# A state-space stage re-tiled: 128 channels of one state per tile, decay from dt directly, states summed by identity matmuls, the next turn prepared in the tile loop

**Trace summary.** One profiled execution on the slowest core, in us unless ns is written; L12 is line 12 of the kernel. 1 busy time (PEld: TensorE's weight loads), 2 busy tenths in 40 slices (PEclk: granted clock), 3 DMA queues, 4 the chain that ended last, 5 costly groups with the idle time before them and its releaser, 6 DMA issues. The chain is left out here.

```text
span 2528.2 us, 29504 instructions
## 1 busy us (share of the span) xinstructions
PE 1917.3 (76%) x9252; PEld 1481.6 (59%) x9252; DVE 1253.9 (50%) x2697; ACT 714.7 (28%) x1290; POOL 735.5 (29%) x627
## 2 busy tenths in 40 slices
PE   5887777679915979797936898897628988349994
PEld 3554555579903868686823757666516656337773
DVE  1224444554447878787844654645344444361112
ACT  0112111246602434343414243442102212002331
POOL 0005424324406212121210220211007666412330
PEclk9558888879956989898967889988558879658997
DMA  3003000021131000000010000000023223301112
GB/s 64 0 0 123 26 7 7 7 71 55 50 101 52 1 0 0 0 0 0 0 49 1 1 0 0 0 0 3 2 60 113 77 91 98 39 21 30 37 37 78
DMA packets 72184, 82.21 MB, mean 33 GB/s; under 512 B 28056, under 2 KB 54766, under 8 KB 71855
## 3 DMA queue, kind: packets, MB, share of 16 engines
q1 hardware_dynamic: 63412, 64.93, 9.2%
q0 software_dynamic: 6912, 15.34, 2.0%
q10 hardware_dynamic: 1787, 1.02, 0.2%
HBM read 69.53 MB, written 11.75 MB: 32 GB/s over the span
## 5 line engine op out<-in xcount | busy, mean ns | idle before, releaser
L1802 POOL TENSOR_TENSOR product_lo<-product,product_hi 128x456 fp32r<-128x456 f32 x96 | 115.6, 1205 | 357.9 <-ACT product_hi L1928 357.9
L532 POOL TENSOR_TENSOR kblock<-qkT,c_mask 128x228 f32<-128x228 f32 (+1 forms) x128 | 108.4, 885 | 338.2 <-DVE qkT L2300 234.1
L143 POOL TENSOR_TENSOR norm_rstd<-norm_var_eps,minus_half 114x4 f32<-114x4 f32 x35 | 38.6, 1103 | 499.3 <-DVE norm_var_eps L131 499.0
L2018 DVE TENSOR_TENSOR_SCAN state<-decay,drive 128x456 f32<-128x456 f32 x96 | 160.8, 1675 | 8.7
L615 DVE TENSOR_REDUCE negmax<-psum 114x6 f32<-114x684 f32 x96 | 83.5, 870 | 148.4 <-PE psum L556 148.4
L574 PEld LDWEIGHTS psum<-vals,probsT 114*114 114x114 f32 x1152 | 129.4, 187 | 19.5 <-issue 7.8
L574 PE MATMUL psum<-vals,probsT 114*114 114x17 f32 (+1 forms) x1152 | 132.0, 259 | 11.1 <-ACT probsT L606 7.9
L597 ACT ACTIVATE probs<-probs 114x684 f32<-114x684 f32 x96 | 74.0, 771 | 211.3 <-DVE probs L619 211.3
L1934 ACT ACTIVATE decay<-psum,decay_rate 128x452 f32<-128x452 f32 x96 | 61.2, 637 | 221.9 <-PE psum L1871 221.9
L556 PE MATMUL psum<-kblock,qkT 128*114 128x228 f32 (+2 forms) x384 | 101.0, 409 | 9.9 <-POOL kblock L532 5.0
L541 PE MATMUL psum<-c_ident 128*114 128x384 f32 x256 | 100.3, 515 | 0.0
(11 more groups left out here) (498 smaller groups left out, 5038.9 us busy)
## 6 DMA issues: line engine op xcount, KB each, us to landing
mix_staged<-i_w_dram SPq DMA_DIRECT2D x32, 288.0 KB, 3.0
plane_raw<-b_w_dram SPq DMA_DIRECT2D x16, 384.0 KB
mix_staged<-i_w_dram SPq DMA_DIRECT2D x16, 384.0 KB, 5.5
back<-rows_out SPq DMA_DIRECT2D x16, 342.0 KB
plane_raw<-b_w_dram SPq DMA_DIRECT2D x8, 576.0 KB
mixed<-i_w_dram SPq DMA_DIRECT2D x16, 288.0 KB
mixed<-i_w_dram SPq DMA_DIRECT2D x8, 384.0 KB
mix_staged<-i_w_dram SPq DMA_DIRECT2D x16, 192.0 KB, 3.4
```

The costliest lines, as they stand in the source:

```text
L532: ins = pool.tensor_tensor(att.kblock[:, b, c, :, :], kT[:, c, cols(b)].unsqueeze(1).to_broadcast(shape), att.mask[:, :].unsqueeze(2).to_b ...
L1802: pool.tensor_tensor(product_lo[:, j % 2, :], product[:, j % 2, :], product_hi[:, j % 2, :].bitcast(F32), ALU.subtract).then_inc(s["produc ...
L2018: v.tensor_tensor_scan(state[:, :], decay[:, k, :], drive[:, :], 0.0, ALU.mult, ALU.add)
```

**Starting point.**

| | before |
|---|---|
| median of 3 runs | 2533.06 us |
| profiled execution, its own time | 2529.94 us |
| its span | 2528.2 us |
| granted TensorE clock, mean over the span | 0.809 |
| busy PE / DVE / ACT / POOL, share of span | 76% / 50% / 28% / 29% |
| state-space stage: first statistics | 731.81 us |
| its first and last scan begin | 808.7 and 1279.9 us |
| next stage: first statistics | 1296.55 us |
| 808.7 to 912.0 us: PE / DVE / ACT / POOL busy | 94.31 / 85.10 / 40.21 / 30.68 us, clock 0.95 |

**Reference program.**

```python
uv = x @ Wi + bi
u, v = (uv[..., :dm], uv[..., dm:])
u_pad = jnp.pad(u, ((0, 0), (K - 1, 0), (0, 0)))
u_conv = bconv + sum((u_pad[:, k:k + L, :] * Wconv[:, k] for k in range(K)))
dt = jax.nn.softplus(u_conv @ Wdt + bdt)
Bt = (u_conv @ WB + bB).reshape(B, L, dm, ds)
Ct = (u_conv @ WC + bC).reshape(B, L, dm, ds)
A = -jnp.exp(A_log)

def step(s, inputs):
    dt_t, u_t, B_tt, C_tt = inputs
    dt_e = dt_t[..., None]
    s = s * jnp.exp(dt_e * A) + dt_e * B_tt * u_t[..., None]
    y = jnp.sum(C_tt * s, axis=-1) + D * u_t
    return (s, y)
...
y = y * jax.nn.sigmoid(v)
return y @ Wo + bo
```

**Patch.** The stage's 16 main tiles hold channels 0 to 127 of one state each, and 8 more hold channels 128 to 191 of two states. dt and dt*u then already stand on the right partitions, so the 4 spreading products go, and so do ScalarE's copy and rounding and GpSimd's remainder. B and C take 5 products each in place of 6, with weights reordered while they are split by ScalarE and VectorE. The gather is one f32 product by the identity matrix. The loop over 96 tiles is written out; norm, input products, convolution, dt and gate of the next turn, and y and output of the turn before, lie between its tiles. The rates and biases in the new row order are loaded two stages earlier by 96 small loads, in SyncE's queue ahead of the expert planes.

```diff
+def load_state_tables(sp, a, tables, loaded):
+    by_channel = a["c_rows"].rearrange("(q n) k j -> j q k n", n=STATES)
+    count = 0
+    for j in range(D // PER):
+        if j * PER < HIGH:
+            parts = [(j * PER, 0, STATES, 0)]
+        else:
+            parts = [(j * PER - HIGH + half * REST, half * STATES // 2, STATES // 2, STATES) for half in range(2)]
+        for row, n, states, t in parts:
+            for k in range(3):
+                sp.dma_start(tables[row:row + PER, k, t:t + states], by_channel[j, :, k, n:n + states],
+                             allow_slow_non_contiguous=True).then_inc(loaded, 16)
+                count += 1
+    return count
...
                 sp.dma_start(routing.affine[:, :], a["b_affine2"]).then_inc(w_loaded, 16)
+                tables_sent = load_state_tables(sp, a, core.state_tables, tables_loaded)
                 for e in range(EARLY):
                     planes.load(sp, a, e)
...
 # ssm_stage, TensorE, one tile and the loop
+                    pe.matmul(out, w.hi[:, 0, m], hi[:, :], start=True, stop=False)
+                    pe.matmul(out, w.hi[:, 0, m], lo[:, :], start=False, stop=False)
+                    pe.matmul(out, w.lo[:, 0, m], hi[:, :], start=False, stop=False)
+                    pe.matmul(out, w.hi[:, 1, m], rest[:, :], start=False, stop=False)
+                    pe.matmul(out, w.lo[:, 1, m], rest[:, :], start=False, stop=True
+                              ).then_inc(s[("b_psum", "c_psum")[kind]], 1)
...
+                    pe.matmul(bank[4 if t < MAIN else 5][:, 0:N], core.ident[:, :], product[g % 3][:, :],
+                              start=t in (0, MAIN), stop=t in (MAIN - 1, TILES - 1)).then_inc(s["gathered"], 1)
...
+                for g in range(TOTAL):
+                    i, t = divmod(g, TILES)
+                    if t == 0:
+                        pe.wait_ge(s["conv_low"], i + 1)
+                    projected(0, g)
+                    projected(1, g)
+                    if g >= 2:
+                        gather(g - 2)
+                    if i + 1 < TURNS and 0 <= t - FIRST_STEP < STEPS:
+                        step(i + 1, t - FIRST_STEP)
+                    if i + 1 < TURNS and 0 <= t - DT_STEP < 2:
+                        dt_step(i + 1, t - DT_STEP)
...
+                    if i and t in (4, 6):
+                        out_product(i - 1, (t - 4) // 2)
...
 # ScalarE
+                    act.activation(per_sample(decay[g % 3][:, :])[:, :, 1:T],
+                                   per_sample(dt[i % 2][:, t // MAIN, :])[:, :, 1:T],
+                                   ACT.Exp, scale=rate[:, t:t + 1]).then_inc(s["decay_ready"], 1)
...
 # VectorE
+                for g in range(TOTAL):
+                    i, t = divmod(g, TILES)
+                    scan_tile(g)
+                    if g + 1 < TOTAL:
+                        drive_tile(g + 1)
+                    product_tile(g)
...
+                    if i and t == 2:
+                        y_part(i - 1, 1)
+                        bias_of(i - 1)
+                        y_gate(i - 1)
+                    if i and t in (5, 7):
+                        add_out(i - 1, (t - 5) // 2)
+                    if t == 18:
+                        y_part(i, 0)
+                    if i + 1 < TURNS:
+                        if t == 0:
+                            statistics(i + 1)
+                        if t == 1:
+                            shifts(i + 1)
+                        if 0 <= t - 8 < TAPS:
+                            conv_step(i + 1, t - 8)
+                        if t == DT_STEP:
+                            conv_low(i + 1)
+                        if t == DT_STEP + 5:
+                            dt_sum(i + 1)
+                        if t == DT_STEP + 6:
+                            dtu_product(i + 1)
```

More of the change, by code:

```diff
@@ L1678, in _, with __init__ @@
                     ins.then_inc(h_done, 1)
+class StateWeights:
+    def __init__(self, sb, name, columns):
+        self.hi = sb(f"{name}_hi", [128, 2, columns], F32R)
+        self.lo = sb(f"{name}_lo", [128, 2, columns], F32R)
+def load_state_tables(sp, a, tables, loaded):
[12 more added lines that the diff above has]
+    return count
 def ssm_stage(core, a):
     nc, bank, h = core.nc, core.bank, core.h
[L1690 to L1693, removed]
+    TILES = D * STATES // 128
+    MAIN = STATES
+    TOTAL = TILES * TURNS
     TAPS = 4
     PAD = TAPS - 1
[L1696 to L1701, removed]
+    PIECE = 512
+    CHANNELS = PIECE // STATES
+    PIECES = [(kind, p) for part in (range(4), range(4, 6)) for kind in range(2) for p in part]
+    HEAD_PIECES = 8
+    RAWS = 3
+    STEPS, FIRST_STEP, DT_STEP = 6, 3, 13
     with ExitStack() as ctx:
@@ L1748, in ssm_stage @@
[L1748 to L1762, removed]
+        raw = [sb("raw", [128, 2, PIECE]) for _ in range(RAWS)]
@@ new lines, in ssm_stage @@
+        weights = [StateWeights(sb, n, D * STATES) for n in ("w_b", "w_c")]
+        per_channel = sb("per_channel", [128, 2, 5 + TAPS])
+        neg_bv = sb("neg_bv", [128, 2])
+        tables = core.state_tables
+        rate = sb("rate", [128, TILES])
+        xn = sb("xn", [T, GROUP, D])
+        u = sb("u", [128, 2, GROUP, PAD + T])
+        soft = sb("soft", [128, 2, N])
+        xT = soft[0:C]
+        y = sb("y", [128, 2, N])
+        gate, conv, dt, dtu = ([sb(n, [128, 2, N]) for _ in range(2)] for n in ("gate", "conv", "dt", "dtu"))
@@ new lines, in ssm_stage @@
+        x_hi, x_lo, x_rest = ([sb(n, [128, N], F32R) for _ in range(2)] for n in ("x_hi", "x_lo", "x_rest"))
+        decay = [sb("decay", [128, N]) for _ in range(3)]
+        drive = [sb("drive", [128, N]) for _ in range(2)]
+        state = [sb("state", [128, N]) for _ in range(2)]
+        product = [sb("product", [128, N]) for _ in range(3)]
+        names = ("w_loaded", "small_ready", "rate_exp", "rate_ready", "high_done", "low_done", "shift_ready", "xn_ready",
+                 "step_psum", "step_read", "conv_step", "conv_high", "conv_low", "dt_psum", "dt_read", "log_ready", "gate_ready",
+                 "dt_ready", "dtu_ready", "b_psum", "c_psum", "decay_ready", "drive_ready", "state_ready",
+                 "product_ready", "gathered", "main_read", "rest_read", "y_ready", "bias_added", "out_psum", "h_done")
@@ new lines, in ssm_stage, with per_sample, rows_of, pieces_of @@
+        s = {n: load_sem(n) for n in names}
+        raw_loaded = [load_sem("raw_loaded") for _ in range(RAWS)]
+        def per_sample(tile):
+            return tile.rearrange("d (b t) -> d b t", b=GROUP)
+        def rows_of(i, b, n=1):
+            return h[:, i * (GROUP * D) + b * D:i * (GROUP * D) + (b + n) * D]
+        def pieces_of(n):
+            kind, p = PIECES[n]
+            w, source = weights[kind], raw[n % RAWS]
+            if p < 4:
+                at = slice(p * CHANNELS, (p + 1) * CHANNELS)
+                return [(source[:, :, :].rearrange("r k (c n) -> r k n c", n=STATES),
+                         *(part[:, :, 0:MAIN * 128].rearrange("r k (n c) -> r k n c", c=128)[:, :, :, at]
+                           for part in (w.hi, w.lo)))]
+            at = slice((p - 4) * CHANNELS, (p - 3) * CHANNELS)
+            by_half = source[:, :, :].rearrange("r k (c f n) -> r k f n c", f=2, n=STATES // 2)
+            return [(by_half[:, :, half],
+                     *(part[:, :, MAIN * 128:].rearrange("r k (n f c) -> r k n f c", f=2, c=REST)[:, :, :, half, at]
+                       for part in (w.hi, w.lo))) for half in range(2)]
@@ L1767, in _ @@
                 raise_to_start(sp, raised)
[L1768 to L1786, removed]
@@ new lines, in by_rows @@
+                def by_rows(main, rest, source):
+                    sp.dma_start(main[0:C], source[:, 0]).then_inc(s["w_loaded"], 16)
+                    sp.dma_start(main[C:HIGH], source[0:HIGH - C, 1]).then_inc(s["w_loaded"], 16)
+                    for part in rest:
+                        sp.dma_start(part, source[HIGH - C:C, 1]).then_inc(s["w_loaded"], 16)
+                sp.dma_start(w_in[:, :, :, 0:D], a["c_wi"].rearrange("d c (m f) -> d c m f", m=2)
+                             ).then_inc(s["w_loaded"], 16)
@@ L1788, in _ @@
+            SMALL = 16 * (1 + 4 + 3)
+            ALL = SMALL + 16 * 5
             @block.gpsimd
             def _(pool):
+                pool.memset(w_dt[REST:128, 1, :], 0.0).then_inc(s["small_ready"], 1)
+                pool.wait_ge(s["small_ready"], 1)
                 norm_rstd(pool, core, norm, 0)
[L1791 to L1806, removed]
+                pool.wait_ge(s["w_loaded"], SMALL)
@@ new lines, in _ @@
+                pool.wait_ge(norm.rstd_ready, turn(0))
+                pool.tensor_copy(w_in[:, :, :, D:256], w_in[:, :, :, HIGH:D]).then_inc(s["small_ready"], 1)
+                pool.wait_ge(s["small_ready"], 2)
+                pool.tensor_copy(w_dt[:, 0, D:256], w_dt[:, 0, HIGH:D]).then_inc(s["small_ready"], 1)
```

(196 more changed lines are left out.)

307 lines of the change are left out of this document (107 added, 200 removed).

**Predicted.** TensorE was taken to pace the loop, VectorE close behind, with 28 us between turns without a scan. 2533 - 112 (turns) - 20 (head) - 4 (end) + 33 (small loads) is about 2430 us, from 2385 to 2485.

**After the run.** The edit saved 5.3% of the run time.

The changed kernel takes 2401.07 us (median; 2397.60 to 2410.76) against 2537.89 us (2526.63 to 2547.58) of the kernel before beside it: a ratio of 0.9469, with a 95% interval of 0.9417 to 0.952. The profiled execution of after took 2397.6 us with a span of 2395.8 us, 132.4 us less than the span of before.

| stretch | before, us | after, us | difference |
|---|---|---|---|
| all that is ahead of the state-space stage's first statistics | 731.8 | 755.0 | +23.2 |
| its head, to the first scan | 76.9 | 73.3 | -3.6 |
| its loop, first scan to the end of the last product | 473.9 | 328.3 | -145.6 |
| its end, to the next stage's first statistics | 14.0 | 10.4 | -3.5 |
| the stages behind it | 1231.7 | 1228.8 | -2.8 |

The account below looks back on a forecast made before the run.

Parts of the forecast that it names:

- VectorE close behind TensorE: In the loop: VectorE needs 0.69 + 1.11 + 0.69 us a tile once GpSimd leaves, some 64 us a turn with gaps.
- Both engines near 80 to 85 us a turn: In the loop: TensorE and VectorE each end near 80 to 85 us a turn; coupled, 90 us was taken.
- The forecast of -112 us for four turns: State-space loop: turns of some 118 us fall to 90 us, without the gap between turns; four save about 112 us.
- A head 20 us shorter: Stage's head: loses the slowed convolution and some waits, but splits eight pieces ahead of the first tile; 20 us saved.
- The 96 small loads at 20 to 50 us: Ahead of the expert planes: at 0.58 us each they delay the planes by 56 us; cost 20 to 50, taken 33.
- The danger named for the other side: Each small load holds its queue 2.5 us, planes come 240 us late, time near 2605 us; chance of slower 0.05.
- An end shorter by a few us: End of the state-space stage: saves a few us, entered as 4 us in the sum.

**Why the prediction was right, and where its terms were off.**

**The forecast** was 2430 us with a range of 2385 to 2485 us, faster with a chance of 0.91. The measured 2401.07 us lies inside, 29 us below the point. That the point is so near is in part luck: the loop saved 34 us more than forecast and the small loads cost some 8 us less, while the head saved 16 us less, so the misses partly cancel.

**The main cause** of the 137 us (2537.89 to 2401.07 us) is the loop over the 96 tiles. It went from 473.9 to 328.3 us because TensorE, which sets its pace, has less to do in a tile and no longer waits between turns. Both were foreseen. Inside a tile, 18 products 0.21 us apart became 10, with one f32 identity product of 0.78 us: a tile with nothing between went from 3.72 to 2.84 us. Between turns, a gap of 28 us without a scan, in which TensorE had 17 us of work at a granted clock of 0.74, is gone, since the next turn is prepared between tiles:

```profile
1031.30:1059.30 28.00, 17.08 (x56) 12.39 (x57) 17.92 (x25) 9.04 (x10) 1.15 (x1) 0.74 0.00 0
```

Giving TensorE four products a tile back cost 67.9 us of the loop; putting the next turn's convolution and dt behind the last tile cost 45.7 us; both together cost 105.5 us. No run put back the other 40 us. Of these, 22.6 us are read from the traces as the rest of the gaps: those of before last 85.0 us together from the last product's end to the next scan, those that were put back 62.4 us (y and the output were left between tiles). The last 17.5 us are not explained; the old chain in which a tile's drive waits for TensorE's spreading and ScalarE's copy was not put back either.

**Step by step.**

- *VectorE close behind TensorE, its scan shortened to 1.11 us by GpSimd's leaving.* The mechanism is right: scans take 1.10 us now, and a GpSimd subtraction put back into each tile made 53 of the 96 take 1.47 us. With it the loop grew by 6.7 us only, because TensorE sets a tile with nothing between at 2.84 us and VectorE has 0.53 us of slack in it. What GpSimd's leaving is worth may be more, since the run put back only part of its effect: the mean scan grew by 0.21 us, and in the kernel before it was 0.58 us longer than now. A scan lengthened by 0.76 us, as most were there, would bring VectorE's own time in such a tile from 2.31 to 3.07 us, past TensorE's 2.84 us; that is an estimate from these numbers of up to 0.23 us a tile or 22 us in all, and no run tried it. The Trainium skill's page "SBUF — State Buffer", under "Who interferes with whom", says that a VectorE instruction with two SBUF inputs contends with a GpSimd instruction that reads SBUF and that the one issued later blocks. The traces agree, as two tiles of the timeline of the kernel before show: the scan that began 0.06 us ahead of the subtraction took 1.11 us and the subtraction 2.00 us; the one that began 0.26 us behind it took 1.87 us and the subtraction 1.17 us.

```profile
1075.83 1.11 DVE L2018 TENSOR_TENSOR_SCAN state<-decay,drive 128x456 f32<-128x456 f32 x1
1075.89 2.00 POOL L1802 TENSOR_TENSOR product_lo<-product,product_hi 128x456 fp32r<-128x456 f32 x1 [3.51 <-ACT product_hi L1928]
...
1079.26 1.17 POOL L1802 TENSOR_TENSOR product_lo<-product,product_hi 128x456 fp32r<-128x456 f32 x1 [1.36 <-ACT product_hi L1928]
...
1079.52 1.87 DVE L2018 TENSOR_TENSOR_SCAN state<-decay,drive 128x456 f32<-128x456 f32 x1
```

- *Both engines near 80 to 85 us a turn, 90 us with a supplement for their waits on each other.* This term was mis-sized. The turn takes 82 us. The supplement of 5 to 10 us did not appear: in the second and third turn TensorE is busy in 80.3 of 81.9 us. The tiles in which VectorE has more to do seem to be made up for by its slack in the others (that B and C have two PSUM banks each, so that TensorE can run ahead, fits this; it was not tried with one). TensorE's granted clock was 1.00 in the second to fourth turn, where a turn of before, with its gap, had a mean of 0.92. The forecast of -112 us for four turns became -145.6 us.
- *A head 20 us shorter.* It is 3.6 us shorter. The convolution came as forecast, 4.93 us (773.85 to 778.78 us) in place of some 15 us beside GpSimd's splitting. What it gained was lost on the weight pieces. Eight pieces must be split ahead of the first C product. ScalarE takes them up again only behind the logarithms, and the last three wait for loads that could start only when an older piece was done. TensorE waits 20.82 us for the eighth. ScalarE's timeline of the changed kernel, then TensorE's first C product:

```profile
798.80 3.75 ACT L1926 ACTIVATE w_b_hi<-raw 128x1024 fp32r<-128x1024 f32 x2
802.43 1.97 ACT L1926 ACTIVATE w_c_hi<-raw 128x1024 fp32r<-128x1024 f32 x1
811.82 1.92 ACT L1926 ACTIVATE w_c_hi<-raw 128x1024 fp32r<-128x1024 f32 x1 [7.41 <-DMA raw<-c_wc_dram]
817.57 1.93 ACT L1926 ACTIVATE w_c_hi<-raw 128x1024 fp32r<-128x1024 f32 x1 [3.84 <-DMA raw<-c_wc_dram]
823.83 1.91 ACT L1926 ACTIVATE w_c_hi<-raw 128x1024 fp32r<-128x1024 f32 x1 [4.33 <-DMA raw<-c_wc_dram]
...
827.71 0.75 PE L1865 MATMUL psum<-x_hi,w_c_hi 128*128 128x456 f32 x1 [20.82 <-DVE w_c_lo L2026]
```

  ScalarE's bracketed waits are 15.6 us together. The pieces are also dear, 1.9 us on either engine for 1024 elements. They are read with a step of 16 elements, so that the weights come out one state after the other; whether the step is the reason was not tried. This chain is read from the trace; no run changed it.
- *The 96 small loads at 20 to 50 us, taken as 33.* They cost 24.6 us up to the norm that waits for GpSimd's split of the planes, and with the loads behind the planes 20.8 us of that went away. Before the change GpSimd did not wait for the planes at all. Now that their loads are issued 51.9 us later it waits 37.6 us, and less the 13.0 us of slack of the norm behind it that makes the 24.6 us. The issue was 0.54 us each, where 0.58 us was assumed. The danger named for the other side, 2.5 us a load, was a supposition, and it did not come.
- *An end shorter by a few us.* It is 3.5 us shorter.

**What to carry to other kernels.**

Count what the pacing engine does in a tile and what it does not do between rounds, and put prices on both: here TensorE's products and the gaps between turns made up 105 of 146 us, while a contention that lengthened 53 of 96 scans by a third was worth 7 us, because it hit an engine with slack. Put such an effect back at its full size before calling it small: the slack was 0.53 us a tile, the effect tried 0.37 us, the one of before 0.76 us. When a table is moved to an earlier stage "for free", look at what stands behind it in the same queue: 96 loads of 0.54 us ahead of others, on which a norm with 13 us of slack hung, gave 25 us back. Work that is freed ahead of a loop is filled by the next thing in order, so read the first tile's last wait before crediting a saving to the head.

**What the runs showed of the hardware.**

With the next turn's convolution and dt put behind the last tile, a gap of 21.3 us arose in which TensorE had only dt products and the B and C of the next tiles to do, 13 us in all. Its granted clock was 0.76 over the gap, where it was 1.00 over turns without one. After 6.18 us without a product, the four f32 instructions of the dt product took 3.41 us at a granted clock of 0.50, the 1.2 GHz level; between tiles of the changed kernel, at a clock of 1.00, the same four took 1.69 us. So a gap also makes its own chain longer. The Trainium skill's page "TensorE: Matmul & The Clock Gate", under "The HAM clock gate", gives 1.2 GHz for an idle and 2.4 GHz for a busy array; the two durations, a factor of two apart, agree.

The strided pieces cost ScalarE 1.88 ns an element (1.92 us for 1024) where its copy of 96x912 elements in order, in the kernel before, took 1.05 ns (0.96 us). The Trainium skill's page "SBUF — State Buffer", under "Specifications (TRN2)", speaks of lines of 16 bytes and of a penalty for each access that goes to a new one. That fits a read with a step of 64 bytes, but no run here changed the step alone.
